# The fourth attention with its mask added by TensorE and its output bias added by one accumulating DMA

### Which function is being tuned?

```python
def _L3_xattn_ref(x, cond, mask, wq, bq, wk, bk, wv, bv, wo, bo):
    ...
    B, N, C = x.shape          # 16, 64, 256
    L = cond.shape[1]          # 64
    H = NUM_HEADS              # 16
    D = C // H                 # 16
    inv_sqrt_d = np.float32(1.0 / np.sqrt(D))
    q = _w8a8_linear(x, wq, bq).reshape(B, N, H, D).transpose(0, 2, 1, 3)
    k = (cond @ wk.T + bk).reshape(B, L, H, D).transpose(0, 2, 1, 3)
    v = (cond @ wv.T + bv).reshape(B, L, H, D).transpose(0, 2, 1, 3)
    scores = jnp.einsum('bhnd,bhld->bhnl', q, k) * inv_sqrt_d + mask[:, None]
    attn = jax.nn.softmax(scores, axis=-1)
    o = jnp.einsum('bhnl,bhld->bhnd', attn, v)
    o = o.transpose(0, 2, 1, 3).reshape(B, N, C)
    return _w8a8_linear(o, wo, bo)
...
x = x + _L3_xattn_ref(_layernorm(x, axis=-1), ctx_2048, mask_BxSxS2_ff0, ...)
x = x + _L3_ffn_ref(_layernorm(x, axis=-1), ...)
```

### What does the change do?

- The score scale 1/4 moves into `bq_own` and `w_own`, by which the queries are scaled and biased.
- The mask is split into two fp32r parts, high by ScalarE and low by GpSimd, and TensorE adds both to the scores in PSUM, through an identity, with one matmul of 512 columns for each part and bank: four a tile.
- VectorE's pass with scale and mask is gone. The maximum and the subtraction read PSUM, in two halves, and the subtraction writes `s`; the scores of the next tile wait for it, bank by bank.
- The output bias is added to all of `m.x` by one accumulating DMA that GpSimd issues, and `emit` waits for it once.
- TensorE and ScalarE do the parts of one loop turn in another order.

The declarations of the new semaphores are left out.

```diff
@@ -2996,9 +2996,11 @@
         w_whole = [st.sb(f"w_whole{n}", [P, NK, D], BF16) for n in range(2)]
         w_q = [st.sb(f"w_q{n}", [P, NK, D], BF16) for n in range(2)]
         w_s = st.sb("w_s", [P, D])
-        bias_o = st.sb("bias_o", [P, D])
         bias_v = st.sb("bias_v", [P, D])
         mask = st.sb("mask", [P, NI, L])
+        mask_hi = st.sb("mask_hi", [P, NI, L], F32R)
+        mask_lo = st.sb("mask_lo", [P, NI, L], F32R)
+        ident_whole = st.sb("ident_whole", [P, P], F32R)
         own = st.sb("own", [P, 4])
         bk = st.sb("bk", [P, NK])
         bq = st.sb("bq", [P, NK])
...
@@ -3089,11 +3093,10 @@
             def _(sp):
                 for t, name in ((bk, "xk_b"), (own, "own")):
                     sp.dma_start(t[:], a[name]).then_inc(own_loaded, 16)
-                for t, name in ((bq, "xq_b"), (mask, "mask")):
-                    sp.dma_start(t[:], a[name]).then_inc(b_loaded, 16)
-                for t, name in ((bias_v, "xv_b"), (bias_o, "xo_b")):
-                    src = a[name]
-                    sp.dma_start(t[:], bass.AP(src.tensor, src.offset, [[0, P], [1, D]])).then_inc(b_loaded, 16)
+                sp.dma_start(mask[:], a["mask"]).then_inc(mask_loaded, 16)
+                sp.dma_start(bq[:], a["xq_b"]).then_inc(b_loaded, 16)
+                src = a["xv_b"]
+                sp.dma_start(bias_v[:], bass.AP(src.tensor, src.offset, [[0, P], [1, D]])).then_inc(b_loaded, 16)
                 sp.wait_ge(m.scale_ready, 1)
                 with nc.allow_non_contiguous_dma(reason="256 scales, once"):
                     for k in range(NK):
@@ -3113,14 +3116,16 @@
 
                 for odd in range(2):
                     nc.gpsimd.memset(v_pairs[64 * odd:64 * odd + 64, :, :, 2 * XC + odd], 1.0).then_inc(zeroed, 1)
-                pool.wait_ge(b_loaded, 4 * 16)
+                pool.wait_ge(zeroed, 3)
+                pool.wait_ge(mask_rounded, 2)
+                nc.gpsimd.tensor_tensor(mask_lo[:], mask[:], mask_hi[:], ALU.subtract).then_inc(mask_split, 1)
                 pool.wait_ge(norm.xn_ready, BY_VECTOR)
                 pool.wait_ge(norm.xn_by_act, NI - BY_VECTOR)
-                for i in range(NI):
-                    pool.wait_ge(exped, i + 1)
-                    nc.gpsimd.tensor_tensor(m.x[:, i, :], m.x[:, i, :], bias_o[:], ALU.add).then_inc(bo_added, 1)
-                    if i in (4, 5):
-                        front.split_low(pool, i - 4)
+                src = a["xo_b"]
+                nc.gpsimd.dma_start(m.x[:], bass.AP(src.tensor, src.offset, [[0, P], [0, NI], [1, D]]),
+                                    accum_op=ALU.add).then_inc(bo_added, 16)
+                for n in range(2):
+                    front.split_low(pool, n)
                 front.set_half()
                 pool.wait_ge(front.half_set, 1)
                 for g in range(2):
@@ -3185,12 +3190,20 @@
                                                    m.ident[:])
                     last.then_inc(q_turned, 1)
 
+                def add_mask(r, part, i):
+                    return nc.tensor.matmul(p_s[r][:], ident_whole[:], bc(part[:, i, :], [0, 8], [1, L]),
+                                            start=part is mask_hi, stop=part is mask_lo)
+
                 def scores(i):
                     pe.wait_ge(q_copied, i + 1)
                     pe.wait_ge(k_copied, 2 if i < NI // 2 else 4)
                     pe.wait_ge(k_by_vector, 2 if i < NI // 2 else 4)
-                    if i >= 1:
-                        pe.wait_ge(masked, 2 * i)
+                    if i == 0:
+                        pe.wait_ge(mask_split, 1)
+                    for r in range(2):
+                        if i >= 1:
+                            pe.wait_ge(shifted, 2 * i - 1 + r)
+                        add_mask(r, mask_hi, i)
                     for k in range(NK):
                         for j in range(2):
                             for r in range(2):
@@ -3200,8 +3213,9 @@
                                         p_s[r][64 * b2:64 * b2 + 64, (2 * k + j) * P:(2 * k + j + 1) * P],
                                         q_t[i % 2][rows, k, j, 64 * b2:64 * b2 + 64],
                                         k_pairs[rows, k, 2 * i + b2, :, :].rearrange("p h l -> p (h l)"),
-                                        start=True, stop=True)
-                    last.then_inc(s_done, 1)
+                                        start=False, stop=False)
+                    for r in range(2):
+                        add_mask(r, mask_lo, i).then_inc(s_done, 1)
 
                 def turn_probs(i):
                     pe.wait_ge(exped, i + 1)
@@ -3278,22 +3292,23 @@
                     if i + 3 < NI:
                         turn_x(i + 3)
                         queries(i + 3)
+                    if i < NI:
+                        weigh(i)
+                    if i + 3 < NI:
+                        turn_q(i + 3)
+                    if i >= 2:
+                        turn_o(i - 2)
                     if i + 2 < NI:
                         scores(i + 2)
-                    if i < NI:
-                        weigh(i)
+                    if i + 1 < NI:
+                        turn_probs(i + 1)
                     if i < 2:
                         two_values(4 + 2 * i)
                         two_values(5 + 2 * i)
                     if i == 0:
                         turn_weights(1)
-                    if i + 3 < NI:
-                        turn_q(i + 3)
                     if i >= 2:
-                        turn_o(i - 2)
                         outputs(i - 2)
-                    if i + 1 < NI:
-                        turn_probs(i + 1)
 
             @block.scalar
             def _(act):
@@ -3337,7 +3352,7 @@
                     if i == 0:
                         act.wait_ge(own_ready, 2)
                     if i >= 2:
-                        act.wait_ge(s_done, i - 1)
+                        act.wait_ge(s_done, 2 * i - 2)
                     for k in range(NK):
                         for j in range(2):
                             last = copy(q_t[i % 2][:, k, j, :], p_q[:, D + k * P:D + (k + 1) * P], ACT.Identity,
@@ -3345,7 +3360,7 @@
                     last.then_inc(q_copied, 1)
 
                 def exps(i):
-                    act.wait_ge(shifted, i + 1)
+                    act.wait_ge(shifted, 2 * i + 2)
                     copy(s[i % 2][:], s[i % 2][:], ACT.Exp).then_inc(exped, 1)
 
                 def copy_probs(i):
@@ -3368,11 +3383,14 @@
                          ACT.Copy).then_inc(o_turned_copied, 1)
 
                 norm.table(act, m.ident)
+                copy(ident_whole[:], m.ident[:], ACT.Copy).then_inc(mask_rounded, 1)
                 norm.scalar(act)
                 act.wait_ge(own_loaded, 2 * 16)
                 act.wait_ge(bk_ready, 1)
                 copy_keys(0)
                 whole_weights(0)
+                act.wait_ge(mask_loaded, 16)
+                copy(mask_hi[:], mask[:], ACT.Copy).then_inc(mask_rounded, 1)
                 act.wait_ge(norm.shift_ready, 1)
                 for i in range(BY_VECTOR, NI):
                     norm.apply_by_act(i)
@@ -3401,18 +3419,18 @@
                         scale_q(i + 3)
                     if i + 1 < NI:
                         exps(i + 1)
-                    if i == 0:
-                        copy_weights(1)
                     if i >= 2:
                         copy_o(i - 2)
                     if i + 3 < NI:
                         copy_q(i + 3)
                     if i + 4 < NI:
                         whole_x(i + 4)
+                    if i + 1 < NI:
+                        copy_probs(i + 1)
+                    if i == 0:
+                        copy_weights(1)
                     if 1 <= i <= NI:
                         whole_o(i - 1)
-                    if i + 1 < NI:
-                        copy_probs(i + 1)
                     if i in (3, 4):
                         front.split_high(act, lambda out, src: copy(out, src, ACT.Copy), i - 3)
 
@@ -3458,21 +3476,17 @@
 
                 def soften(i):
                     n = i % 2
-                    dve.wait_ge(s_done, i + 1)
                     if i >= 2:
                         dve.wait_ge(p_turned, 2 * (i - 1))
-                    m_i = mask[:, i, :]
-                    m_b = bass.AP(m_i.tensor, m_i.offset, [list(m_i.ap[0]), [0, 8], [1, L]])
                     for r in range(2):
-                        v.scalar_tensor_tensor(s[n][:, 8 * r:8 * r + 8, :],
-                                               p_s[r][:].rearrange("p (h l) -> p h l", h=8), XC ** -0.5,
-                                               m_b, ALU.mult, ALU.add).then_inc(masked, 1)
-                    dve.wait_ge(masked, 2 * i + 2)
-                    v.tensor_reduce(top[n][:], s[n][:], axis=AX.X, op=ALU.max).then_inc(topped, 1)
-                    dve.wait_ge(topped, i + 1)
-                    t = top[n][:]
```

(27 more changed lines are left out.)

### What does the profiler show before the change?

The page is one execution under the profiler, slowest core; times in us unless marked ns, Lnnn a source line. Parts: engine busy times, 40 slices in busy tenths (PEclk is TensorE's granted clock), DMA queues, the critical chain, the costliest instruction groups (busy, mean ns, idle before and its releaser), DMA issues. The chain is left out here.

```text
span 1207.9 us, 21125 instructions
## 1 busy us (share of the span) xinstructions
PE 1059.1 (88%) x6964; PEld 768.2 (64%) x6967; DVE 906.4 (75%) x1700; ACT 777.5 (64%) x1242; POOL 542.1 (45%) x728
## 2 busy tenths in 40 slices
PE   4889956599899978999889999999867698999998
PEld 2544524344577856555668888888656476888886
DVE  4667988623787767798787777777788877777777
ACT  5567868389656744777437777777475355777774
POOL 8242637002526613126525666666201156666662
PEclk8788977799999998999989999999997699999999
DMA  5763130378224315541223344333110001344441
GB/s 185 223 190 104 47 88 1 93 190 213 94 59 126 113 35 160 155 138 51 62 79 114 122 153 160 122 122 113 42 18 2 27 13 56 120 123 120 118 125 68
DMA packets 73711, 124.97 MB, mean 103 GB/s; under 512 B 10224, under 2 KB 43440, under 8 KB 72998
## 3 DMA queue, kind: packets, MB, share of 16 engines
q1 hardware_dynamic: 71910, 117.60, 33.2%
q0 software_dynamic: 864, 6.03, 1.5%
q10 hardware_dynamic: 864, 0.39, 0.1%
HBM read 107.95 MB, written 15.45 MB: 102 GB/s over the span
## 5 line engine op out<-in xcount | busy, mean ns | idle before, releaser
L2128 POOL TENSOR_TENSOR f_up_lo<-f_w_up,f_up_hi 128x1024 fp32r<-128x1024 f32 (+1 forms) x70 | 164.7, 2352 | 164.1 <-ACT f_up_hi L1978 164.1
L1136 ACT ACTIVATE a_probs<-a_p_sc 128x1024 f32<-128x1024 f32 x192 | 189.3, 1019 | 27.2 <-PE a_p_sc L1008 19.6
L1280 DVE TENSOR_REDUCE a_maxes<-a_p_max 128x2 f32<-128x512 f32 x256 | 160.0, 680 | 49.5 <-PE a_p_max L975 49.1
L1008 PE MATMUL a_p_sc<-a_q,a_k 75*128 75x256 bf16 (+1 forms) x768 | 118.7, 282 | 12.9 <-DMA a_q<-a_neg_t 8.1
L1813 PE MATMUL f_p_y<-f_hid_hi,f_down_hi 128*128 128x512 f32 x304 | 121.0, 398 | 4.0 <-DVE f_hid_lo L2280 1.9
L1813 PE MATMUL f_p_y<-f_hid_lo,f_down_hi 128*128 128x512 f32 x304 | 119.9, 394 | 0.0
L1813 PE MATMUL f_p_y<-f_hid_hi,f_down_lo 128*128 128x512 f32 x304 | 119.4, 393 | 0.0
L1029 PE MATMUL a_p_out<-a_probs,all_v 128*32 128x256 f32 x1536 | 111.5, 402 | 0.0
L1008 PEld LDWEIGHTS a_p_sc<-a_q,a_k 75*128 75x128 bf16 (+1 forms) x768 | 68.8, 100 | 61.2 <-ACT a_probs L1136 21.5
L2245 DVE TENSOR_TENSOR f_p_u<-f_p_u,p_x_t 128x512 f32<-128x512 f32 x67 | 46.9, 699 | 78.9 <-PE f_p_u L1799 78.8
L975 PE MATMUL a_p_max<-a_k,a_q 72*128 72x256 bf16 x512 | 90.8, 290 | 13.2 <-DMA a_q<-q_parts 8.1
(11 more groups left out here) (427 smaller groups left out, 2750.3 us busy)
## 6 DMA issues: line engine op xcount, KB each, us to landing
f_coef<-coef SPq DMA_DIRECT2D x43, 512.0 KB, 3.7
f_w_up<-in_w SPq DMA_DIRECT2D x70, 256.0 KB, 3.0
a_q<-q_parts SPq DMA_DIRECT2D x48, 288.0 KB
f_w_down<-in_w SPq DMA_DIRECT2D x76, 128.0 KB, 2.1
a_k<-k_plain SPq DMA_DIRECT2D x96, 96.0 KB
a_k<-k_unit SPq DMA_DIRECT2D x24, 192.0 KB
outs<-p_out SPq DMA_DIRECT2D x32, 128.0 KB, 2.0
p_whole<-outs SPq DMA_DIRECT2D x32, 128.0 KB, 2.6
```

The source lines that it names most:

```text
L1008: last = nc.tensor.matmul(p_sc[pair % 2][:, h % 2, t * D:(t + 1) * D], k_of(b, h, K_ROWS)[:, t * P:(t + 1) * P], q_of(b, h, K_ROWS), start ...
L1136: nc.scalar.activation(probs[b % 2][:, 2 * pair:2 * pair + 2, :, :].rearrange("p h t d -> p h (t d)"), p_sc[pair % 2][:], ACT.Exp, scale=s ...
L1280: nc.vector.tensor_reduce(maxes[b % 3][:, :, h], p_max[:, n % 3, :].rearrange("p (t d) -> p t d", t=NK), axis=AX.X, op=ALU.max, negate=Tru ...
L2128: nc.gpsimd.tensor_tensor(up_lo[slot(t, 2)][:, 0:width], w_up[slot(t, 2)][:, 0:width], up_hi[slot(t, 2)][:, 0:width], ALU.subtract).then_i ...
```

### How fast was the old version?

| | |
|---|---|
| time, median of 3 runs | 1210.97 us (1207.23 to 1227.05) |
| profiled execution: its own time | 1209.67 us |
| profiled execution: its span | 1207.9 us |
| TensorE (PE) busy, share of the span | 1059.1 us, 88% |
| TensorE weight loads (PEld) | 768.2 us, 64% |
| VectorE (DVE) | 906.4 us, 75% |
| ScalarE (ACT) | 777.5 us, 64% |
| GpSimd (POOL) | 542.1 us, 45% |

### What was predicted before the run?

The prediction took VectorE to bound the fourth attention's tile pipeline: eight tiles at 0.9 us gained, 7.2 us, plus 0.8 us for the last tile's chain, make 8 us; 1210.97 - 8 gives 1203 us, range 1196 to 1210.

### Faster or slower?

New time over old: 0.9956, so close to no change.

| | before | after |
|---|---|---|
| median | 1212.11 us (1207.23 to 1227.05, 20 runs) | 1206.26 us (1203.16 to 1211.77, 20 runs) |
| ratio | | 0.9956, 95% interval 0.994 to 0.9971: 5.3 us less |
| profiled execution: its own time, its span | 1209.67 us, 1207.9 us | 1211.35 us, 1209.5 us |

What follows compares the result with a forecast made beforehand.

Steps and rivals of the forecast that it cites:

- VectorE sets that period: Fourth attention, eight token tiles, one about every 8 us: VectorE was claimed to set that pace, busy 7.52 and 7.62 us.
- 0.9 us a tile gained, eight times 7.2 us: Fourth attention: of 1.4 us less VectorE work a tile, 0.9 was counted as gained, over eight tiles 7.2 us.
- two windows of 8 us: Fourth attention, from 909 and at 933 us: VectorE busy 7.52 and 7.62 us, TensorE 5.70 and 7.14.
- GpSimd's additions: Output bias in the fourth attention: without these 0.77 us additions, VectorE passes beside them shorten by an estimated 0.3 us a tile.
- VectorE's new load of 6.1 us: Fourth attention: VectorE's work a tile after the change, under which TensorE's 5.70 us plus 1.6 us was said to fit.
- TensorE's new order hides this: Fourth attention: scores must wait for the subtraction; the new order was to hide this behind VectorE's other 4 us.
- TensorE's four matmuls: Fourth attention: four added matmuls of 512 columns a tile, about 0.4 us each, 1.6 us a tile.
- The prediction's way to the other side: Fourth attention: TensorE at low clock limits at about 9.5 us a tile, giving 1223 us; slower by over 2% had 0.02.
- the accumulating DMA costs nothing: Output bias in the fourth attention: the DMA has some 40 us before the first output needs it, so no cost.
- A shorter tail: End of the fourth attention: the last tile's chain is shorter, worth 0.8 us.

### Why was the prediction right in size and wrong in its mechanism?

The kernel was forecast at 1203 us, 8 us less, in a range of 1196 to 1210; it took 1206.26 us, 5.3 us less by the ratio. The direction and the range held. The reasoning behind them did not, and that the number came near is luck.

**The main cause.** The reordering of TensorE's and ScalarE's loops is the part that gains: put alone into the kernel before, it takes the ratio to 0.9972 (0.9954 to 0.9989), 3.4 us, against 0.9956 (0.994 to 0.9971), 5.3 us, for the whole change. In the old order TensorE made the scores of tile i + 2 ahead of the weighing of tile i, and VectorE stood idle 5.3 us in the stage for the weighing; in the new order that wait is 0.1 us. What the rest of the change adds to it, 1.9 us by the difference of these ratios, is within their intervals, and without the new order it costs: the changed kernel with the old order took 1218.83 us, 0.76% more than the kernel before, with 21.3 us of VectorE idle for the weighing. Whether the part in TensorE's or that in ScalarE's loop does it was not tried apart.

**The step that failed** was "VectorE sets that period", and from it the term "0.9 us a tile gained, eight times 7.2 us". It was read from a busy share of 94 and 95% in two windows of 8 us; over the seven periods, from the first softmax to the eighth, VectorE was busy 87% (50.66 of 57.94 us), and 4.2 of the 7.3 us of idle time were four waits for the weighing. With GpSimd's additions replaced by the DMA alone, a turn at nearly the same clock (0.83 and 0.82) took 9.18 us both times, with VectorE's work in it down from 8.13 to 7.62 us. With the whole change but the old order, VectorE had 10.5 us less to do and the seven periods grew from 57.94 to 65.17 us. VectorE's work did fall as forecast, by 9.8 us in seven periods (1.4 us a tile), but the profile shows it come back as waits for scores, 12.2 us of them in the stage; the seven periods fell by 2.1 and 5.1 us in two profiles, and by 5.1 us with the order alone, where VectorE lost only 1.9 us of work.

The sum behind that term does not hold either. TensorE's 5.70 us and the new 1.6 us were said to fit under VectorE's new load of 6.1 us, but they make 7.3. So in both windows the prediction's own numbers put TensorE's work above VectorE's (7.3 and 8.7 against 6.1 and 6.2 us), and the 0.9 of 1.4 us a tile that was counted as gained is not worked out from them.

**"TensorE's new order hides this"** took the order for a shield of the new wait. It is that, worth 9.2 + 5.3 = 14.5 us to the changed kernel by the ratios, but it is also the gain, and the prediction gave it no price of its own.

**TensorE's four matmuls** were priced at 0.4 us each, 1.6 us a tile. They took 0.54 and 0.49 us on average, 13.8 us in all, 1.7 a tile, from 0.39 us at full clock to 0.80 at the low one. With all of them left out the kernel took 1203.04 us, and its stage was 3.6 and 7.2 us shorter than in two profiles with them. That would put a quarter to a half of their busy time on the path, but two profiles of one kernel differ by 3.6 us too, and the times do not confirm it: 0.9937 (0.9908 to 0.9966) without them, 0.9956 and 0.9974 for the changed kernel, and 0.9939 for the changed kernel with GpSimd's additions put back, which has the matmuls too. The prediction's way to the other side, TensorE at the low clock and a tile in about 9.5 us, did not come: the granted clock over the seven periods was 0.91 and 0.97, and a tile took 8.0 and 7.5 us on average.

**GpSimd's additions** were priced at 0.3 us a tile of VectorE time. The stretch is real but smaller, 0.2 us a tile (1.5 us in seven periods), and getting rid of it gained nothing that could be seen: with the DMA in place of the additions, and nothing else changed, the ratio was 1.0011 (0.999 to 1.0033). VectorE's pass over 256 elements takes 353 ns on average without these additions and 463 ns in the changed kernel with them. One such pass of the kernel before, with the addition that starts together with it:

```profile
924.22 0.72 POOL L3121 TENSOR_TENSOR all_x<-all_x,c_bias_o 128x256 f32<-128x256 f32 x1 [7.54 <-ACT c_s L3349]
924.22 0.87 DVE L2549 TENSOR_SCALAR c_o<-c_o,c_o_factor 128x256 f32<-128x256 f32 x1
```

The Trainium skill, "SBUF — State Buffer", section "Who interferes with whom", says why such a pass waits: a VectorE instruction that uses both of its ports, as `tensor_scalar` can, and a GpSimd instruction cannot run together, and the one that comes later is blocked for the whole of the other. By that rule the trace agrees, with 0.87 us beside an addition of 0.72 us and 0.35 us without one. That the lock costs no time here comes from the waits beside it. That the accumulating DMA costs nothing was not measured apart from the additions that it replaces; the exchange as a whole left the time between 1.2 us less and 4.0 us more.

**The ends.** A shorter tail was priced at 0.8 us; from the eighth softmax to the next stage it took 19.77 us before and 17.95 and 17.24 us after, 1.8 to 2.5 us less, 0.9 of which the order gives alone (18.9 us). The clock in this stretch differed as well, 0.59 before, 0.70 and 0.82 after. Missed was the lead: two matmuls of the high and two of the low part stand on either side of the first scores (1.05 and 0.73 us), and the first softmax came 1.7 and 1.9 us later after the stage's start, at a clock of 0.90 and 0.82 in the lead. In the changed kernel with the old order the lead ran at full clock, as before, and took 16.33 us, 0.8 more than the 15.49 before. So two errors of opposite sign, the missing price of the order and the overpriced freeing of VectorE, met near the measured value by luck.

**What stays open.** The granted clock over the seven periods was 0.79 before and 0.77 with the DMA alone, but 0.89 with the new order alone and 0.91 and 0.97 in the changed kernel. For the same matmuls TensorE was busy 43.81 us before and 39.84 with the new order. The clock is not all of the order's gain. The second and third periods have the same clock in the kernel before (1.00 and 0.83) and with the order alone (1.00 and 0.84), and they are 1.2 us shorter together. The changed kernel with the old order had a higher clock than the kernel before (0.87 in the seven periods, 0.939 against 0.934 over the whole program, on average over its runs) and was the slowest of all. But how much of the rest of the gain is the clock stays open, and so does whether the order raises it: over the whole program it was 0.935 on average with the order alone against 0.934 before, a smaller difference than that between single runs of one kernel. Left open as well is whether the mask on TensorE gains anything over the order alone: the changed kernel with GpSimd's additions put back has the order and the mask on TensorE, and its ratio of 0.9939 (0.9915 to 0.9962) is 4.0 us better than that of the order alone, but the intervals overlap, and its stage in the profile is 3.7 us longer.

### What carries over to other kernels?

An engine that is busy 94% of a window, here 87% of the pipelined loop, need not bound the loop. Take the share over whole periods, and where it has a recurring wait, find what ends that wait and look at what stands ahead of it in the other engine's queue. Work for a later tile belongs behind the work that the busiest engine asks for next; such a reordering costs no instruction, and it is to be tried by itself before work is moved from one engine to another. When a change moves work and also reorders, each part alone is worth a run: here the reorder alone made 3.4 of 5.3 us, and the rest without it lost 9.2.

### What was not expected of the hardware?

The same program's stage took 91.0 and 87.4 us in two profiles, with VectorE's work equal to 0.02 us in the seven periods, and the granted clock at 0.91 and 0.97. In the first of them the scores of one tile took 1.10 us at the full clock and 1.99 us at half of it, and with TensorE on the path this goes into the period at once: the same tile's period was 8.4 us at 0.80 and 6.9 us at 1.00 in the other profile. The accumulating DMA of 1 MB, whose source is one row of 1 KB repeated 1024 times, cost GpSimd 1.7 us to issue, and the kernel that has it alone was no slower (1.0011).
